# A recurrence with its bias laid by TensorE, inputs 128 wide for one half, and an empty first step in the loop

**Profiler page.** The page is one execution under the profiler, slowest core; times in us unless marked ns, Lnnn a source line. Parts: engine busy times, 40 slices in busy tenths (PEclk is TensorE's granted clock), DMA queues, the critical chain, the costliest instruction groups (busy, mean ns, idle before and its releaser), DMA issues.

```text
span 242.1 us, 26132 instructions
## 1 busy us (share of the span) xinstructions
PE 196.6 (81%) x12584; PEld 156.1 (64%) x12584; DVE 82.1 (34%) x266; ACT 121.9 (50%) x520; POOL 0.2 (0%) x4
## 2 busy tenths in 40 slices
PE   7383788888888888888888888888888888888885
PEld 6262566666666666666666666666666666666664
DVE  1322234343434343433333333333333333333331
ACT  3132355555555555555555555555555555555553
POOL 0000000000000000000000000000000000000000
PEclk9768599999999999999999999999999999999999
DMA  6208997010202020020202010020202001020212
GB/s 194 77 5 271 407 411 303 22 66 0 87 0 87 0 88 0 0 87 0 87 0 87 0 54 34 1 87 0 87 0 87 0 10 78 0 87 0 87 43 43
DMA packets 6956, 18.01 MB, mean 74 GB/s; under 512 B 1440, under 2 KB 2720, under 8 KB 6944
## 3 DMA queue, kind: packets, MB, share of 16 engines
q1 hardware_dynamic: 6800, 17.72, 19.4%
q10 hardware_dynamic: 144, 0.15, 0.3%
HBM read 9.47 MB, written 8.39 MB: 74 GB/s over the span
## 4 chain that ended last, share of the span: by engine, by line
PE 57%; ACT 27%; issue 12%; DMA 2%; SPq 1%
PE bank L158 57%; ACT h_ring L149 27%; DMA wh_sb<-in_wh 2%; SPq L111 0%; SPq L109 0%; SPq L110 0%; SPq L108 0%
## 5 line engine op out<-in xcount | busy, mean ns | idle before, releaser
L149 ACT ACTIVATE h_ring<-bank,w_t 128x32 f32<-128x32 f32 x512 | 119.1, 283 | 114.1 <-PE bank L158 114.1
L158 PE MATMUL bank<-h_ring,wh_sb 128*32 128x32 f32 x8192 | 130.7, 202 | 29.4 <-issue 4.7
L158 PEld LDWEIGHTS bank<-h_ring,wh_sb 128*32 128x32 f32 x8192 | 103.6, 111 | 62.3 <-ACT h_ring L149 60.0
L158 PE MATMUL bank<-x_ring,wx_sb 128*32 128x64 f32 x4160 | 110.6, 224 | 10.5 <-issue 10.5
L258 DVE TENSOR_TENSOR x<-x,h_ring 128x128 f32<-128x128 f32 x129 | 37.6, 291 | 152.2 <-ACT h_ring L149 152.2
L158 PEld LDWEIGHTS bank<-x_ring,wx_sb 128*32 128x32 f32 x4160 | 74.2, 113 | 17.3 <-issue 17.3
L244 DVE TENSOR_TENSOR x<-x,g_t 128x256 f32<-128x256 f32 x64 | 26.7, 418 | 0.0
L244 DVE TENSOR_TENSOR x_ring<-x,g_t 128x256 f32<-128x256 f32 x63 | 26.4, 418 | 0.0
L158 PE MATMUL bank<-ones 128*32 128x128 bf16 x136 | 4.2, 301 | 1.0 <-DVE ones L261 1.0
L158 PEld LDWEIGHTS bank<-ones 128*32 128x32 bf16 x136 | 3.5, 139 | 1.0 <-DVE ones L261 1.0
L158 PE MATMUL bank<-w_t,wh_sb 128*32 128x32 f32 x32 | 0.5, 198 | 2.2 <-DMA wh_sb<-in_wh 2.2
(11 more groups left out here) (9 smaller groups left out, 2.3 us busy)
## 6 DMA issues: line engine op xcount, KB each, us to landing
x<-in_x SPq DMA_DIRECT2D x15, 512.0 KB, 11.0
out_dram<-x SPq DMA_DIRECT2D x15, 512.0 KB, 2.9
x<-in_x SPq DMA_DIRECT2D x2, 256.0 KB, 5.2
w_t<-in_w SPq DMA_DIRECT2D x1, 256.0 KB, 3.3
wx_sb<-in_wx SPq DMA_DIRECT2D x1, 256.0 KB, 5.7
wh_sb<-in_wh SPq DMA_DIRECT2D x1, 256.0 KB, 5.8
out_dram<-x SPq DMA_DIRECT2D x1, 256.0 KB, 2.2
w_t<-in_w_cond ACTq DMA_DIRECT2D x1, 145.5 KB, 2.9
```

The source lines that it names most:

```text
L149: nc.scalar.activation(h_ring[:, m, s * B:(s + 1) * B], z_of(s, m), ACT.Tanh, bias=w1_t[:, m, D + B + 2:D + B + 3]).then_inc(h_ready[s][m], 1)
L158: done = nc.tensor.matmul(out[q:q + 32], weights[:, q:q + 32], moving, start=start, stop=stop, skip_group_check=True)
```

**Starting point.**

- median of 3 runs: 244.78 us (244.16 to 245.06)
- the profiled execution: 243.91 us, its span 242.1 us
- PE busy: 196.6 us (81%), 12584 records
- PEld busy: 156.1 us (64%)
- ACT busy: 121.9 us (50%)
- DVE busy: 82.1 us (34%)
- chain that ended last: PE 57%, ACT 27%, issue 12%, DMA 2%, SPq 1%
- tanh of the loop (L149), 128x32, x512: 119.1 us, mean 283 ns
- recurrence products x8192: 130.7 us, mean 202 ns
- inputs' products, 64 wide, x4160: 110.6 us, mean 224 ns
- loads of x, 15 of 512 KB: 11.0 us from issue to landing
- DMA queue q8, kind instruction: 6 packets, 0.10 MB
- granted TensorE clock, 0 to 6 / 10 to 16 / 22 to 30 / 30 us to the end: 1.00 / 0.50 / 0.57 / 1.00

**Task.**

```python
h = silu(q_pool @ W1.T + b1)
gate = sigmoid(h @ W2.T + b2)          # (32, 256)
x = x + (x + gate * x)                 # what the first layer comes to
xW = einsum('ntd,dh->nth', x, Wx) + b
def step(prev_h, xw):
    next_h = tanh(prev_h @ Wh + xw)
    return next_h, next_h
h_t = scan(step, cond_1024, xW over time)
x = x + h_t
```

**Change tried.**

`b` is no longer ScalarE's bias column: three rows of it are loaded onto partitions 32, 64 and 96 of a cleared tile, VectorE makes the second and third row the remainders after the bfloat16 parts of the ones ahead, and a bfloat16 product with ones opens each accumulator with their sum. The accumulators of half m=0 hold a part's four steps in one bank, so its inputs are laid 128 columns wide; half m=1 keeps two banks a part and 64 columns. What is laid in which step is written out in `fill`: nothing in step 0, which stands right behind the loop's branch. The loop's code comes to three blocks. The warm-up products are fewer and wider. The first load of `x` has four steps instead of eight, one chunk of `x` is loaded once step 6 is done, and the fourteen others once the second turn's step 0 is done, where all fifteen followed step 5 before.

```diff
-        bank = [[[ctx.enter_context(nc.psum_tensor(f"bank_{q}{e}{m}", [P, 512], F32)) for m in range(HALVES)]
-                 for e in range(2)] for q in range(2)]
-        z_ps = [[bank[1][layer][m][:, 256:256 + B] for m in range(HALVES)] for layer in range(2)]
-        def z_of(s, m):
-            cols = s % PART // 2 * B
-            return bank[s // PART][s % 2][m][:, cols:cols + B]
+        bank_e = [ctx.enter_context(nc.psum_tensor(f"bank_e{q}", [P, 512], F32)) for q in range(2)]
+        bank_l = [[ctx.enter_context(nc.psum_tensor(f"bank_l{q}{e}", [P, 512], F32)) for e in range(2)]
+                  for q in range(2)]
+        gate_bank = [ctx.enter_context(nc.psum_tensor(f"gate_bank_{m}", [P, 512], F32)) for m in range(HALVES)]
...
+        idle_ps = bank_e[1][:, 256:512]
...
+        def high_half(tile):
+            return tile.bitcast(BF16).rearrange("p (n two) -> p n two", two=2)[:, :, 1]
+        def z_of(s, m, steps=1):
+            part, of = divmod(s, PART)
+            return bank_l[part][of % 2][:, of // 2 * B:(of // 2 + steps) * B] if m else \
+                bank_e[part][:, of * B:(of + steps) * B]
...
-        FIRST = TURN * B
+        FIRST = PART * B
...
-            sp.wait_ge(h_ready[5][1], 1)
             for c in range(1, CHUNKS):
+                if c == 1:
+                    sp.wait_ge(h_ready[6][1], 1)
+                if c == 2:
+                    sp.wait_ge(h_ready[0][1], 2)
                 sp.dma_start(x1[:, c, :, :], x[:, c, :, :]).then_inc(x_loaded[c], DMA)
...
+        @block.gpsimd
+        def _(pool):
+            nc.gpsimd.memset(b_parts[:], 0.0).then_inc(b_cleared, 1)
         @block.scalar
         def _(act):
             act.dma_start(w1_t[:, 1, :], w1_cond[:, 1, :]).then_inc(w1_loaded[1], DMA)
+            act.wait_ge(b_cleared, 1)
+            act.dma_start(b_parts[32:97:32, :], b_rows).then_inc(b_loaded, DMA)
...
                 s = t % TURN
                 for m in range(HALVES):
                     act.wait_ge(z_whole[m], t + 1)
-                    nc.scalar.activation(h_ring[:, m, s * B:(s + 1) * B], z_of(s, m), ACT.Tanh,
-                                         bias=w1_t[:, m, D + B + 2:D + B + 3]).then_inc(h_ready[s][m], 1)
+                    nc.scalar.activation(h_ring[:, m, s * B:(s + 1) * B], z_of(s, m), ACT.Tanh)\
+                        .then_inc(h_ready[s][m], 1)
...
         def _(pe):
+            def warm_up(n):
+                for _ in range(n):
+                    nc.tensor.matmul(idle_ps, ones[:], ones[:, 0:1].to_broadcast([P, 256]), start=True, stop=True)
...
-            def warm_up(n, into):
+            def keep_warm(n):
                 for _ in range(n):
-                    by_columns(into[:, 256:256 + P], ones[:], ones[:], start=True, stop=True)
+                    by_columns(idle_ps, ones[:], ones[:, 0:1].to_broadcast([P, 256]), start=True, stop=True)
...
-            def lay_input(part, e, k, m, opens):
-                moving = x_ring[:, k, part * PART * B:(part + 1) * PART * B]\
-                    .rearrange("p (s e b) -> p s e b", e=2, b=B)[:, :, e, :]
-                into = bank[part][e][m][:, 0:2 * B].rearrange("p (s b) -> p s b", b=B)
-                return by_columns(into, wx_sb[:, k, m * P:(m + 1) * P], moving, start=opens)
+            def lay_bias(s, steps, m, opens=True):
+                by_columns(z_of(s, m, steps), high_half(b_parts[:, m * P:(m + 1) * P]), ones[:, 0:steps * B],
+                           start=opens)
+            def lay_input(s, steps, k, m):
+                stride = 2 if m else 1
+                moving = x_ring[:, k, :].rearrange("p (s b) -> p s b", b=B)[:, s:s + (steps - 1) * stride + 1:stride, :]
+                return by_columns(z_of(s, m, steps).rearrange("p (s b) -> p s b", b=B), wx_sb[:, k, m * P:(m + 1) * P],
+                                  moving)
...
             pe.wait_ge(ones_ready, 1)
-            warm_up(22, bank[0][1][0])
...
-            warm_up(6, bank[0][1][0])
+            keep_warm(2)
...
-                warm_up(3, bank[0][1][0])
+            keep_warm(3)
             pe.wait_ge(wh_loaded, DMA)
             for m in range(HALVES):
                 for k in range(HALVES):
                     recur(0, k, m, cond_t[:, k, :], start=(k == 0))
+            pe.wait_ge(b_ready, 2)
+            lay_bias(0, 4, 0, opens=False)
+            lay_bias(0, 2, 1, opens=False)
...
-                    done = lay_input(0, 0, k, m, opens=False)
+                    done = lay_input(0, 2 if m else 4, k, m)
                 done.then_inc(z_whole[m], 1)
-            pe.wait_ge(first_input_ready, 3)
             for k in range(HALVES):
-                for m in range(HALVES):
-                    lay_input(0, 1, k, m, opens=(k == 0))
+                lay_input(1, 2, k, 1)
+            def fill(s, turn):
+                if s == 1:
+                    pe.wait_ge(input_ready[1], turn)
+                    lay_bias(4, 4, 0)
+                    lay_input(4, 4, 0, 0)
+                if s == 2:
+                    lay_input(4, 4, 1, 0)
+                    lay_bias(4, 2, 1)
+                if s == 3:
+                    lay_input(4, 2, 0, 1)
+                    lay_input(4, 2, 1, 1)
+                    lay_bias(5, 2, 1)
+                if s == 4:
+                    lay_input(5, 2, 0, 1)
+                    lay_input(5, 2, 1, 1)
+                    lay_bias(0, 4, 0)
+                if s == 5:
+                    pe.wait_ge(input_ready[0], turn)
+                    lay_input(0, 4, 0, 0)
+                    lay_bias(0, 2, 1)
+                    lay_input(0, 2, 0, 1)
+                if s == 6:
+                    lay_input(0, 4, 1, 0)
+                    lay_input(0, 2, 1, 1)
+                if s == 7:
+                    lay_bias(1, 2, 1)
+                    lay_input(1, 2, 0, 1)
+                    lay_input(1, 2, 1, 1)
             with nc.Fori(1, TURNS + 1, engines=bass.OrderedEngineSet([pe.engine]), head_slot={pe.engine: 0}) as turn:
                 for s in range(TURN):
-                    part = 1 - s // PART
-                    if s % PART == 0:
-                        pe.wait_ge(input_ready[part], turn)
-                    for m in range(HALVES):
-                        lay_input(part, s % PART // 2, s % 2, m, opens=(s % 2 == 0))
+                    fill(s, turn)
                     for k in range(HALVES):
                         pe.wait_ge(h_ready[s][k], turn)
...
                 dve.wait_ge(z_ready, m + 1)
...
+            dve.wait_ge(b_loaded, DMA)
+            nc.vector.tensor_tensor(b_parts[64:97, :], b_parts[64:97, :], high_half(b_parts[64:97, :]), ALU.subtract)\
+                .then_inc(b_ready, 1)
+            dve.wait_ge(b_ready, 1)
+            nc.vector.tensor_tensor(b_parts[96:97, :], b_parts[96:97, :], high_half(b_parts[96:97, :]), ALU.subtract)\
+                .then_inc(b_ready, 1)
...
+                scale_first(m)
+            dve.wait_ge(x_loaded[0], DMA)
             scale(0, 1, in_place=False).then_inc(input_ready[1], 1)
-            dve.wait_ge(first_input_ready, 3)
+            dve.wait_ge(first_input_ready, HALVES)
...
+    gate_b = np.stack([inputs["L0_cond_b1"], inputs["L0_cond_b2"]], axis=1)
...
+        "b_rows": np.stack([b, b, b]),
```

More of the change, by code:

```diff
@@ L12, with build @@
 DMA = 16
-def build(nc, x, w1_cond, w2, wx, wh, out):
+def build(nc, x, w1_cond, w2, wx, wh, b_rows, out):
     CHUNKS, HALVES, N = x.shape[1:]
     D = HALVES * P
-    B = w1_cond.shape[2] - D - 3
+    B = w1_cond.shape[2] - D - 2
     CS = N // B
@@ L34, in sem @@
             return ctx.enter_context(nc.semaphore(name))
-        w1_t = sb("w1_t", [P, HALVES, D + B + 3])
+        w1_t = sb("w1_t", [P, HALVES, D + B + 2])
         cond_t = w1_t[:, :, D:D + B]
@@ L43, in build @@
         ones = sb("ones", [P, P], BF16)
+        b_parts = sb("b_parts", [P, D])
         table_t = sb("table_t", [P, 1])
@@ L57, in build @@
         h_ring = sb("h_ring", [P, HALVES, TURN * B])
-        bank = [[[ctx.enter_context(nc.psum_tensor(f"bank_{q}{e}{m}", [P, 512], F32)) for m in range(HALVES)]
-                 for e in range(2)] for q in range(2)]
-        z_ps = [[bank[1][layer][m][:, 256:256 + B] for m in range(HALVES)] for layer in range(2)]
-        def z_of(s, m):
-            cols = s % PART // 2 * B
-            return bank[s // PART][s % 2][m][:, cols:cols + B]
+        bank_e = [ctx.enter_context(nc.psum_tensor(f"bank_e{q}", [P, 512], F32)) for q in range(2)]
+        bank_l = [[ctx.enter_context(nc.psum_tensor(f"bank_l{q}{e}", [P, 512], F32)) for e in range(2)]
+                  for q in range(2)]
+        gate_bank = [ctx.enter_context(nc.psum_tensor(f"gate_bank_{m}", [P, 512], F32)) for m in range(HALVES)]
+        z_ps = [[gate_bank[m][:, 0:B] for m in range(HALVES)], [bank_l[1][m][:, 256:256 + B] for m in range(HALVES)]]
+        idle_ps = bank_e[1][:, 256:512]
[5 more added lines that the diff above has]
+                bank_e[part][:, of * B:(of + steps) * B]
```

(27 more changed lines are left out.)

**Outcome.** The edit saved 18.0% of the run time.

The changed kernel takes 200.51 us (199.77 to 201.58, 4 runs), the kernel before 244.76 us on the same chip: ratio 0.8198, 95% interval 0.8153 to 0.8243. The profiled execution took 200.03 us, with a span of 198.2 us.

What follows compares the result with a forecast made beforehand. The prediction took the steady loop as bound by a latency chain from tanh to recurrence products to tanh, launches 0.85 us apart. Sum: 244.8 - 2.4 - 4.9 - 1.0 = 236.5 us, range 233.5 to 239.8 us.

Steps and rivals of the forecast that it cites:

- The step that failed: Recurrence's tanh in the steady loop: ran at 283 ns with a bias column, no change expected without it.
- The branch: Step behind the loop's branch: with nothing laid in step 0, restart ends before tanh; 0.08 us less, 31 times, about 2.4 us.
- The first pass: First pass of the loop: less loop code and later loads remove the 4.3 us code wait, plus some 0.6 us behind it.
- The term of 1 us: TensorE's 2.14 us wait after the prologue: fewer warm-up instructions may shorten it, counted as 1 us.
- Bias products and wide inputs: Steady loop: 24 more short products a turn; heaviest step, number 5, needs some 0.40 us and stays hidden in available time.

**Why the prediction was right on three points and wrong by 36 us.**

**The main cause.** The recurrence's tanh lost its bias column, and that alone shortened every step. With the column taken off the kernel before and nothing else changed, it took 213.5 us instead of 244.6 us; with a column of zeros put back into the changed kernel, it took 234.7 us instead of 200.5 us. The tanh falls from 283 to 197 ns, the second tanh of a step follows the first by 0.10 us, not 0.19 us, and the step falls from 0.853 to 0.718 us: 255 x 0.135 = 34.4 us of the 44.3 us. Most of the rest is the first pass of the loop (7.2 us) and the step behind the branch (2.0 us).

**The step that failed.** The forecast of 236.5 us said that tanh had run at 283 ns with a bias column, and that it expected no change without one. It was a term of zero that nothing in the profile bore out, for the one operation on the chain whose operands the change altered, in each of 256 steps. The runs showed 86 ns less a launch and 0.135 us less a step. All recurrence tanh of the kernel before had the column, so their group could not show the difference. But the same trace had a launch without one (groups by form, kernel before, ScalarE):

```profile
L137 ACT ACTIVATE z<-bank,w_t 128x32 f32<-128x32 f32 x2 | 0.6, 290 | 0.0
L135 ACT ACTIVATE tanh_z<-bank,half_b 128x32 f32<-128x32 f32 x2 | 0.6, 288 | 1.8 <-PE bank L158 1.8
L141 ACT ACTIVATE tanh_z<-bank,half_b 128x32 f32<-128x32 f32 x2 | 0.5, 283 | 0.8 <-PE bank L158 0.8
L131 ACT ACTIVATE table_t<-ones 128x1 f32<-128x1 bf16 x1 | 0.2, 203 | 0.0
```

Every launch with a column takes 283 to 290 ns, tanh or identity; the one without takes 203 ns. It is 1 wide and not 32, and reads bfloat16, so it was no proof, but the 80 ns were a rival to be priced. Times 256 they make 20 us; the closer second tanh, which they do not price, makes up the rest of the 34.4 us. The Trainium skill, "ScalarE: Activation LUTs", section "What ACT_TABLE_LOAD costs", states that each [128,1] pointer operand adds about 93 ns to an ACTIVATE and that back-to-back ACTIVATEs overlap by about 93 ns. The traces agree: 283 - 197 = 86 ns, and the second tanh starts about 0.10 us before the first one ends in both forms (0.19 us behind its start at 283 ns, 0.10 us at 197 ns). So a shorter launch brings the next one closer by as much.

**The branch: right, 2.0 us for 2.4 us.** The forecast was that the queue's restart would end before tanh does once nothing is laid behind it. The step behind the branch fell from 0.919 us to the 0.718 us of the others; 31 x 0.066 us over the ordinary step is 2.0 us. With eight products laid there again the changed kernel took 206.6 us. The empty step was worth more in the changed kernel (6.1 us) than the forecast gave it. Shorter steps hide less of the restart: with the bias column alone taken off the kernel before, its step behind the branch was 0.120 us longer than the others, where it had been 0.066 us. With the eight products it was 0.168 us; the difference between these two was not taken apart.

**The first pass: right in kind, 7.2 us for 5.9 us.** The forecast took 4.9 us for the wait where the first pass ends, blamed on code being loaded amid fifteen loads of x, and 1 us for the wait ahead of the loop. Later loads alone, in the kernel before, cut the first of these from 4.30 to 1.83 us and the time by 2.6 us. The other 1.83 us is gone only in the changed kernel, whose loop has three blocks of code. No kernel isolates the missing block, but the traces point to it. In the kernel before, the wait stands ahead of the very last product of the first pass and ends 2.4 us after the fifth packet of the queue for code starts. The changed kernel has four packets in all. With its loads of x put back early, the fourth did not start until 20.59 us, yet TensorE had gone through the branch without a wait for code. That kernel took 200.8 us, no more than could be noise; its last wait for code began 0.25 us behind the burst's start and stayed at 1.83 us.

The term of 1 us is the one mis-sized: no wait is left ahead of the loop, where it had been 2.14 us (1.7 us in two other runs with the same warm-up). But two remain inside the first pass, 0.68 and 1.83 us, where 0.37 and 1.14 us stood besides the two named. All long waits together fell from 8.0 to 2.5 us. The slow clock is gone too (granted clock 0.50 from 10 to 13 us and from 25 to 28 us before, after idle stretches of TensorE; 1.00 in both after). What a shorter prologue and the clock each gave was not taken apart.

The Trainium skill, "Runtime: NRT & Kernel Launch", section "Instruction fetch mechanics", has code arriving in blocks of 16 KiB and a taken branch stalling where its target isn't in the current window of two pages. The size agrees: the queue's 6 packets are 0.10 MB. A stall at each branch is not what the trace shows, though the loop is over three blocks long. In the kernel before, TensorE's restart behind the first branch takes 0.31 us, with the 4.30 us standing ahead of that branch, the weight loads behind the thirty others start 0.29 to 0.46 us late, and the 6 packets are those of the whole run of 32 passes.

**Bias products and wide inputs: right.** They were forecast to stay hidden in the waits for ScalarE. Each of the eight steps of the changed kernel takes 0.718 us on average, the heaviest (step 5) included, although TensorE is now busy for 92% of the span. With the old layout and no bias products the step without a column was 0.718 us as well: in the steady loop, layout and widths gave and cost nothing. But it was closer than the forecast said, which took its idle time from the longer step with a column. In such a step, with the column of zeros put back, 0.14 us is left idle between the inputs' and the recurrence's weight loads of step 5. Without the column 0.02 us is left (timeline after, step 5):

```profile
102.25 0.20 PEld L185 LDWEIGHTS bank_l<-x_ring,wx_sb 128*32 128x32 f32 x8
102.47 0.16 PEld L185 LDWEIGHTS bank_e<-h_ring,wh_sb 128*32 128x32 f32 x8
```

The terms other than tanh's thus come near to what was forecast: with a column of zeros, the changed kernel took 234.7 us, 9.9 us less than the kernel before, where 8.3 us less had been forecast for all of it.

**What to carry to other kernels.**

On a chain of latencies, list every operand that the change adds to or takes from an operation on the chain, and price each from a row that has the other form, be it a warm-up launch; "no change expected" needs a row too. Here a per-partition bias column cost 86 ns a launch of 32 columns and 0.135 us a step with two such launches, so in a recurrence like this it pays to let TensorE add the bias into the accumulator while it would wait. Count that waiting time anew for the shorter step. Put a loop's branch where the queue would wait anyway, with nothing behind it that must be issued first, and start bulk loads once the loop's code has passed through once (2.6 us here).

**What was not expected of the hardware.**

- Dropping the column gave 0.135 us a step, more than the 0.086 us by which a launch got shorter: the second launch also came 0.09 us closer to the first, and TensorE's pause between the halves went.
- A column of zeros costs as much as one with values (288 and 280 ns for the two halves, where the mean with `b` was 283 ns).
- A burst of bulk loads stretched a wait for code from 1.83 to 4.30 us when it was already running for 3 us (burst from 18.33 us, wait from 21.36 us), and not at all when it had begun 0.25 us before. It did so by putting off the start of the packet of code: in the kernel before, TensorE went on 2.4 us after that start with the burst on (23.21 to 25.66 us) and with later loads (20.34 to 22.72 us).
